# Attention scores from single float32 queries and keys in place of stacked fp16 parts

## The edit

Keys and queries are kept in float32, once. At the start ScalarE packs one copy of each head's columns out of the repeated weights, so a projection is one product of 128 columns. VectorE writes the keys four times (`k_sel`), each copy with the rows of the heads of the other groups zeroed, and for layer 0 adds the bias, loaded by four small transfers (`k_col`), in the same instruction. ScalarE copies the queries (`qT`). Scores are contracted in float32 over 32 rows (four heads, of which three are zeroed): for the maxima one product of 512 columns per strip in place of four fp16 ones of 128. A strip now holds four consecutive heads, so `probs_times_v` writes the column strip `g` and runs over four strips in turn.

```diff
@@ loads, on the queue of SyncE
-            sp.dma_start(q_bias[:, :], t["q_bias"]).then_inc(bias_loaded, 16)
+            sp.dma_start(q_bias[:, :].rearrange("p (h d) -> p h d", h=HEADS), once(t["q_bias"])).then_inc(bias_loaded, 16)
+            for g in range(GROUPS):
+                sp.dma_start(k_col[STRIP * g:STRIP * (g + 1), :],
+                             t["consts"][:, 130 + g:131 + g].rearrange("(j r d) o -> j r d o", j=GROUPS, r=PARTS)[:, 0, :, :],
+                             allow_slow_non_contiguous=True).then_inc(k_col_loaded, 16)
             sp.dma_start(wide[:, :], t["wide"].partition_broadcast(128)).then_inc(wide_loaded, 16)
             sp.dma_start(proj1[:, :], t["proj1"]).then_inc(later_loaded, 16)
@@ VectorE
-            def bias_k(b):
...
-                nc.vector.tensor_tensor(k_full[:, b, :, :], ps_k[0][b].rearrange("p (g s) -> p g s", g=GROUPS),
-                                        k_bias.unsqueeze(2).broadcast_to([128, GROUPS, 128]), ALU.add).then_inc(k_kept, 1)
-            def split_k(l, b):
...
-                nc.vector.scalar_tensor_tensor(k_stack[:, l, b, :, :], k_hi[:, b, :, :], k_minus, k_full[:, b, :, :],
-                                               ALU.mult, ALU.add).then_inc(k_split, 1)
-            def split_q(l, b):
...
+            def group_rows():
+                dve.wait_ge(consts_loaded, 16)
+                nc.vector.tensor_reduce(in_group[:, :], eye.rearrange("p (s j d) -> p j s d", s=STRIPS, j=GROUPS),
+                                        AX.XY, ALU.add).then_inc(group_made, 1)
+            def select_k(l, b):
+                pair = [128, GROUPS, 128]
+                k = ps_k[l][b].unsqueeze(1).broadcast_to(pair)
+                group = in_group[:, :].unsqueeze(2).broadcast_to(pair)
+                dve.wait_ge(group_made, 1)
+                dve.wait_ge(k_made, BATCHES * l + b + 1)
+                if l:
+                    nc.vector.tensor_tensor(k_sel[:, l, b, :, :], k, group, ALU.mult).then_inc(k_selected, 1)
+                else:
+                    dve.wait_ge(k_col_loaded, 16 * GROUPS)
+                    nc.vector.scalar_tensor_tensor(k_sel[:, l, b, :, :], k, k_col[:, :], group,
+                                                   ALU.add, ALU.mult).then_inc(k_selected, 1)
@@ ScalarE: round_k, round_q, keep_k go; pack_k(0), pack_q(0) stand first, pack_k(1), pack_q(1) around keep_v
+            def pack_k(l):
...
+                nc.scalar.activation(wk[l].rearrange("p (h d) -> p h d", h=HEADS), once((proj0, proj1)[l][:, 0:S]),
+                                     ACT.Copy).then_inc(wk_packed, 1)
...
+            def keep_q(l, b):
                 act.wait_ge(q_made, BATCHES * l + b + 1)
+                nc.scalar.activation(qT[:, b, :], own[:, b, 0:128], ACT.Copy).then_inc(q_done, 1)
@@ TensorE: project_k, project_q and bias_q are one product each
-                for g in range(GROUPS):
-                    last = nc.tensor.matmul(out[:, 128 * g:128 * g + 128], wk[l][:, 128 * g:128 * g + 128], ctxT[:, b, :],
-                                            start=True, stop=True, skip_group_check=True)
-                last.then_inc(k_made, 1)
+                nc.tensor.matmul(out, wk[l], ctxT[:, b, :], start=True, stop=True, skip_group_check=True).then_inc(k_made, 1)
@@ scores_for_max
-                for g in range(GROUPS):
-                    for j in range(2):
-                        rows = slice(STRIP * (2 * u + j), STRIP * (2 * u + j + 1))
-                        last = nc.tensor.matmul(unit_scores[MAX_PAIR[l][n]][:, j, g, :], q_stack[rows, b, g, :], k_stack[rows, l, b, g, :],
...
+                for j in range(2):
+                    rows = slice(STRIP * (2 * u + j), STRIP * (2 * u + j + 1))
+                    last = nc.tensor.matmul(unit_scores[MAX_PAIR[l][n]][:, j, :, :], qT[rows, b, :], k_sel[rows, l, b, :, :],
...
@@ scores_for_exp
-                        nc.tensor.matmul(out, k_stack[rows, l, b, g, :], q_stack[rows, b, g, :],
+                        nc.tensor.matmul(out, k_sel[rows, l, b, g, :], qT[rows, b, :],
@@ probs_times_v
-                for g in range(GROUPS):
-                    for j in range(2):
+                for j in range(2):
+                    for g in range(GROUPS):
                         strip = 2 * u + j
-                        last = nc.tensor.matmul(own[STRIP * strip:STRIP * (strip + 1), b, 128 * g:128 * g + 128],
-                                                v_one[:, l, b, STRIPS * g + strip, :], probs[:, n % 2, GROUPS * j + g, :],
+                        last = nc.tensor.matmul(own[STRIP * g:STRIP * (g + 1), b, 128 * strip:128 * strip + 128],
+                                                v_one[:, l, b, GROUPS * strip + g, :], probs[:, n % 2, GROUPS * j + g, :],
                                                 start=True, stop=True, skip_group_check=True,
-                                                tile_position=(0, STRIP * strip))
+                                                tile_position=(0, STRIP * g))
```

More of the change, by code:

```diff
@@ L51, in gated_cross_attention_stack @@
         wide = sb("wide", [128, t["wide"].shape[0]])
-        q_bias = sb("q_bias", [1, t["q_bias"].shape[1]])
+        q_bias = sb("q_bias", [1, D])
+        k_col = sb("k_col", [128, 1])
         proj1 = sb("proj1", [128, t["proj1"].shape[1]])
@@ L61, in gated_cross_attention_stack @@
         S = GROUPS * 128
-        wk, wq, wv = ([p[:, lo:hi] for p in (proj0, proj1)] for lo, hi in ((0, S), (S, 2 * S), (2 * S, 2 * S + D)))
-        eye, q_minus, k_minus = consts[:, 0:128], consts[:, 128:129], consts[:, 129:130]
-        k_bias, gate_w = consts[:, 130:130 + GROUPS], consts[:, 130 + GROUPS:130 + GROUPS + EXPERTS]
+        wk, wq = ([sb(f"{name}{l}", [128, D])[:, :] for l in range(LAYERS)] for name in ("wk", "wq"))
+        once = lambda w: w.rearrange("p (h r d) -> p h r d", h=HEADS, r=PARTS)[:, :, 0, :]
+        wv = [p[:, 2 * S:2 * S + D] for p in (proj0, proj1)]
+        eye, gate_w = consts[:, 0:128], consts[:, 130 + GROUPS:130 + GROUPS + EXPERTS]
         max_rows = consts[:, 130 + GROUPS + EXPERTS:130 + GROUPS + EXPERTS + GROUPS]
@@ L87, in gated_cross_attention_stack @@
         xnT = sb("xnT", [128, BATCHES, 128])
[L88 to L92, removed]
+        in_group = sb("in_group", [128, GROUPS])
+        k_sel = sb("k_sel", [128, LAYERS, BATCHES, GROUPS, 128])
+        qT = sb("qT", [128, BATCHES, 128])
         v_one = sb("v_one", [128, LAYERS, BATCHES, HEADS, STRIP])
@@ L156, in gated_cross_attention_stack @@
         unit_scores = [pairs[:, p, :, :].rearrange("p j (g k) -> p j g k", g=GROUPS) for p in range(3)]
-        ps_k = [[pairs[:, 0, 0, :], pairs[:, 1, 0, :]], [pairs[:, 2, 1, :], pairs[:, 2, 0, :]]]
+        ps_k = [[pairs[:, 0, 0, 0:128], pairs[:, 1, 0, 0:128]], [pairs[:, 2, 1, 0:128], pairs[:, 2, 0, 0:128]]]
         ps_v = [pairs[:, 2, 0, TOKENS * l:TOKENS * (l + 1)].rearrange("p (b d) -> p b d", b=BATCHES) for l in range(LAYERS)]
@@ L175, in gated_cross_attention_stack @@
             sem("consts_loaded"), sem("wide_loaded"), sem("bias_loaded"))
+        k_col_loaded, group_made, wk_packed, wq_packed = (
+            sem("k_col_loaded"), sem("group_made"), sem("wk_packed"), sem("wq_packed"))
         later_loaded, ffn_loaded, experts_loaded, out_stored = (
@@ L184, in gated_cross_attention_stack @@
             sem("xnT_done"))
[L185 to L188, removed]
+        k_made, k_selected, v_made, v_done, v1_done = (
+            sem("k_made"), sem("k_selected"), sem("v_made"), sem("v_done"), sem("v1_done"))
+        q_made, q_done = sem("q_made"), sem("q_done")
         max_scores, max_done, neg_hi, neg_done, max_turned, maxT_done = (
@@ L351, in normalise @@
                                         ALU.subtract, ALU.mult).then_inc(xn_done, 1)
-            def bias_k(b):
+            def group_rows():
                 dve.wait_ge(consts_loaded, 16)
-                dve.wait_ge(k_made, b + 1)
-                nc.vector.tensor_tensor(k_full[:, b, :, :], ps_k[0][b].rearrange("p (g s) -> p g s", g=GROUPS),
-                                        k_bias.unsqueeze(2).broadcast_to([128, GROUPS, 128]), ALU.add).then_inc(k_kept, 1)
-            def split_k(l, b):
-                dve.wait_ge(k_hi_done, BATCHES * l + b + 1)
-                nc.vector.scalar_tensor_tensor(k_stack[:, l, b, :, :], k_hi[:, b, :, :], k_minus, k_full[:, b, :, :],
-                                               ALU.mult, ALU.add).then_inc(k_split, 1)
-            def split_q(l, b):
[L366 to L369, removed]
+                nc.vector.tensor_reduce(in_group[:, :], eye.rearrange("p (s j d) -> p j s d", s=STRIPS, j=GROUPS),
[12 more added lines that the diff above has]
+                                                   ALU.add, ALU.mult).then_inc(k_selected, 1)
             def bias_v():
@@ L623, in _ @@
             eye_bf16()
+            group_rows()
             normalise(0, 1)
-            bias_k(0)
-            split_k(0, 0)
```

(92 more changed lines are left out.)

## The computation

```python
def attention(q, k, v, Wq, bq, Wk, bk, Wv, bv, Wo, bo, mask=0):      # layer 1: no biases, additive mask
    qh, kh, vh = (split_heads(t @ W + b) for t, W, b in ((q, Wq, bq), (k, Wk, bk), (v, Wv, bv)))
    scores = einsum('bhqd,bhkd->bhqk', qh, kh) / sqrt(8) + mask
    return merge_heads(softmax(scores, -1) @ vh) @ Wo + bo

x = x + tanh(g_xattn[0]) * attention(layernorm(x), ctx, ctx, ...)          # layer 0
x = x + tanh(g_ffn[0])   * mixture(layernorm(x))     # 8 experts, best 2, silu(h1) * h2, all float32
x = x + tanh(g_xattn[1]) * attention(layernorm(x), ctx, ctx, ..., mask)    # layer 1
x = x + tanh(g_ffn[1])   * ternary_ffn(layernorm(x)) # weights to -1, 0, 1; activations to 8 bits
```

## Baseline

| | |
|---|---|
| time, median of 3 runs | 97.69 us (97.54 to 97.77) |
| span in the profiled execution | 91.7 us on core 0, the slowest; 89.8 to 91.7 us over the cores |
| time of the profiled execution itself | not listed with this profile; its span stands 6.0 us under the median time |
| TensorE products busy | 74.1 us (81%), 697 instructions |
| VectorE busy | 58.3 us (64%) |
| ScalarE busy | 39.1 us (43%) |
| GpSimd busy | 18.7 us (20%) |
| HBM read | 5.88 MB, nearly all in the first 28 us |

### Profiler output for the unedited kernel

The page is one execution under the profiler, slowest core; times in us unless marked ns, Lnnn a source line. Parts: engine busy times, 40 slices in busy tenths (PEclk is TensorE's granted clock), DMA queues, the critical chain, the costliest instruction groups (busy, mean ns, idle before and its releaser), DMA issues.

```text
span 91.7 us, 1891 instructions; the slowest of 8 cores (89.8 to 91.7 us)
## 1 busy us (share of the span) xinstructions
PE 74.1 (81%) x697; PEld 57.4 (63%) x698; DVE 58.3 (64%) x177; ACT 39.1 (43%) x82; POOL 18.7 (20%) x33
## 2 busy tenths in 40 slices
PE   5905999999889869999999999688999984705380
PEld 2205899889656749999999999536564662301130
DVE  0042333984968977977986556987738266469951
ACT  0500403297973657333332467631642452824140
POOL 7342078100007220020002009912000020020000
PEclk9999999999999999999999999999999999655555
DMA  1975998988620000000000000000000000000001
GB/s 10 259 163 154 307 343 234 308 247 258 212 76 0 7 0 4 0 0 4 0 7 0 0 0 7 0 0 0 0 0 7 4 0 0 0 0 0 7 0 57
DMA packets 5275, 6.13 MB, mean 67 GB/s; under 512 B 401, under 2 KB 4625, under 8 KB 5138
## 3 DMA queue, kind: packets, MB, share of 16 engines
q1 hardware_dynamic: 4834, 5.42, 20.2%
q10 hardware_dynamic: 432, 0.59, 2.9%
HBM read 5.88 MB, written 0.13 MB: 66 GB/s over the span
## 4 chain that ended last, share of the span: by engine, by line
PE 50%; DVE 16%; issue 10%; POOL 8%; DMA 7%; ACT 6%; POOLq 1%; SPq 0%; DVEq 0%; ACTq 0%
PE pairs L1126 13%; DMA ctxT_sb<-in_ctxT 7%; PE pairs L996 6%; PE own L1004 6%; POOL masked_sb L298 5%; PE pairs L1143 4%; PE own L983 3%; PE pairs L1026 3%; DVE neg_max_sb L394 3%; PE own L1143 2%; ACT probs_sb L833 2%; PE pairs L1109 2%; PE pairs L1041 2%; POOL rstd_sb L262 1%; PE own L1079 1%
## 5 line engine op out<-in xcount | busy, mean ns | idle before, releaser
L1126 PE MATMUL pairs<-xn2T_sb,w_sb 128*128 128x128 f32 x128 | 16.8, 279 | 0.0
L1126 PEld LDWEIGHTS pairs<-xn2T_sb,w_sb 128*128 128x128 f32 x128 | 15.3, 192 | 0.3
L868 ACT ACTIVATE silu_sb<-pairs 128x256 f32<-128x256 f32 x16 | 6.1, 383 | 9.1 <-PE pairs L1126 9.0
L996 PE MATMUL pairs<-ctxT_sb,proj_sb 128*128 128x128 f32 x32 | 6.3, 358 | 3.3 <-DMA ctxT_sb<-in_ctxT 3.3
L394 DVE TENSOR_REDUCE neg_max_sb<-pairs 128x8 f32<-128x1024 f32 x6 | 7.2, 1223 | 1.7 <-PE pairs L1041 1.7
L996 PEld LDWEIGHTS pairs<-ctxT_sb,proj_sb 128*128 128x128 f32 x32 | 5.5, 261 | 4.3 <-DMA ctxT_sb<-in_ctxT 4.2
L1079 PE MATMUL own<-probs_sb,v_one_sb 128*32 128x128 f32 x128 | 7.6, 276 | 0.7 <-ACT probs_sb L833 0.6
L262 POOL TENSOR_TENSOR rstd_sb<-var_eps_sb,minus_half_sb 128x1 f32<-128x1 f32 x4 | 2.2, 550 | 26.3 <-DVE var_eps_sb L449 26.3
L1079 PEld LDWEIGHTS own<-probs_sb,v_one_sb 128*32 128x32 f32 x128 | 6.1, 109 | 1.8 <-ACT probs_sb L833 1.4
L531 DVE TENSOR_TENSOR hidden_sb<-silu_sb,pairs 128x256 f32<-128x256 f32 x16 | 6.7, 417 | 0.7 <-ACT silu_sb L868 0.3
L298 POOL TENSOR_TENSOR masked_sb<-plain_scores_sb,mask_scaled_sb 128x512 f32<-128x512 f32 x4 | 5.0, 1268 | 6.0 <-ACT plain_scores_sb L822 6.0
(11 more groups left out here) (143 smaller groups left out, 141.8 us busy)
## 6 DMA issues: line engine op xcount, KB each, us to landing
w_sb<-in_w12T SPq DMA_DIRECT2D x1, 2048.0 KB, 16.0
w_sb<-in_w3T SPq DMA_DIRECT2D x1, 1024.0 KB, 17.3
proj_sb<-in_proj SPq DMA_DIRECT2D x1, 576.0 KB, 7.8
proj_sb<-in_proj ACTq DMA_DIRECT2D x2, 256.0 KB, 4.3
w_gu_sb<-in_gate_upT SPq DMA_DIRECT2D x1, 512.0 KB, 8.1
w_dn_sb<-in_w_downT SPq DMA_DIRECT2D x1, 256.0 KB, 11.0
wide_sb<-in_wide SPq DMA_DIRECT2D x1, 130.0 KB, 7.0
x_sb<-in_x SPq DMA_DIRECT2D x1, 128.0 KB, 3.7
```

The lines of the kernel that those rows point to most:

```text
L868: nc.scalar.activation(silu[:, n % 2, :, :], ps_up12[n % 2][:, 0, :, :], ACT.Silu).then_inc(silu_done, 1)
L996: last = nc.tensor.matmul(out[:, 128 * g:128 * g + 128], wk[l][:, 128 * g:128 * g + 128], ctxT[:, b, :], start=True, stop=True, skip_group ...
L1126: last = nc.tensor.matmul(ps_up12[n % 2][:, half, k, :], w12[:, e, at:at + 128], xn2T[:, b, :], start=True, stop=True, skip_group_check=True)
```

## Expected

The prediction took an order of waits, not one engine, to bound the kernel. First stage +1.5, experts +0.3, last batch +1.1 and a slow TensorE in the opening about 0.4 summed to +3.3 us: 101.0 us, range 97.0 to 104.5.

## Measured

Run time went up by 12.4%.

The kernel after takes 109.51 us (109.22 to 110.09), the kernel before beside it 97.62 us: ratio 1.1243, interval 1.1133 to 1.1353, slower. In three later sets of runs, on three chips, the kernel before took 93.05, 92.92 and 93.22 us. In the second of these the unchanged kernel after took 109.9 us: ratio 1.1814, interval 1.173 to 1.1898. So it is the kernel before that stood 4.6 us higher in the first comparison; its profile has a span of 91.7 us, like the runs at 93, and no profile shows what held it at 97.6.

A forecast was written before the change was run, and what follows sets the result against it.

The forecast's parts named there:

- The sign: Whole kernel: slower, chance 0.75, against faster 0.20 and within 0.2% 0.05.
- The clock term: Opening: an unfilled TensorE may stay at the first projections' slow rate, 0.26 us an instruction against 0.11; adds about 0.4 us.
- a unit of the exponentials: Float32 scores for the exponentials: 1.2 us taken, between 0.9 if strips overlap and 1.8 if not; fp16 about 0.45.
- the two units of the maxima of the last batch entry: Last batch's scores for the maxima: 0.42 us together before, 1.8 to 2.1 us in float32, so +1.5 us.
- The sum: All stages: first stage +1.5, experts +0.3, last batch +1.1, slow TensorE in the opening about 0.4; +3.3 us.
- the opening's four units: First stage, before the first values' product: 0.5 to 0.7 us longer each, about +2.5 us, less 1 for slack and earlier work.
- the experts' two: Experts' stage: two score units take 1.1 us, the query projection gives back 0.7; +0.3 us.
- the maxima and one unit of the exponentials: Last batch: maxima +1.5, first exponentials' unit +0.7, projection and split give back 0.8, values' product 0.3; +1.1 us.
- up to the experts: First stage: about +2.5 us for four longer score units, less 1 for slack and earlier work; +1.5 us.
- 0 to -1 us: First stage: removed projections and splits save little, as the copy at 21.62 us stays behind loads; four transfers issued ahead.
- The way to the other side: Whole kernel: float32 strips overlap fully, splits and projections shorten the opening, load waits were slack; 95.5 us, faster's chance 0.20.

## Looking back

### Why the prediction was wrong

It foresaw 101.0 us (97.0 to 104.5) and "slower"; the kernel took 109.51 us. The sign was right, the size was not: 3.3 us were foreseen, and 11.9 measured beside the kernel before in the first comparison, 17.0 in the later one, from which the shares below are taken.

**The main cause: float32 score products, run at half of TensorE's clock for the first 41 to 48 us.** The opening of the changed kernel, with fewer products and new waits, lost the clock, and the products that the change made longer then ran at 1.2 GHz. Two single steps back give its two factors, against a kernel before of 93 us and a kernel after of 109.9 us. With the keys and queries in fp16 and all else left, the kernel took 97.11 us: 12.8 us less (0.139 of the kernel before, by the ratios). With the float32 products left and only products of zeros added in TensorE's waits of the opening, which kept the clock up, it took 101.07 us: 8.8 us less. The two overlap, because a product that is long at the full rate is twice as long at half. In spans: 90.6 us is typical of the kernel before. With the opening's projections issued four times and a few products of zeros in it, the one core that kept the full rate with fp16 keys and queries took 87.0 us (3.6 saved), and one that kept it with float32 took 96.0 (9.0 added by float32 alone). With single projections and more zeros the float32 kernel took 98.3 us on average, and without the zeros, at half rate, 103.4 to 108.0 (5 to 10 added).

**The clock term was the worst miss.** The prediction said that an unfilled TensorE in the opening "may stay at the slow rate" and set 0.4 us for it. It named the mechanism and priced only the opening. The half rate lasted past the opening through the whole first attention: on core 4 the granted clock is 0.50 from 12 to 44 us, though TensorE is busy 9.93 of 10 us between 24 and 34. Worth 8.8 us. That the float32 products are not needed for it is shown by the fp16 form with the same thin opening: there too the experts' first eight instructions took 1.91 us and the third group 0.89 on core 0, and all eight cores were at half rate until 34 us. That the opening decides is shown by the zeros, which stand in the opening alone. Its long waits (on core 0 1.38 us for the copy of the queries and 1.89 for the packed weights of layer 1) are new with the change. What it costs is shown inside one execution of a kernel with fourfold projections and a few zeros: the one core that stayed at half rate behind a wait of 2.05 us ended at 111.7 us, the seven others at 96.0 to 99.2. Six of those waited there too, 0.59 to 2.33 us, and kept the full rate or had it back soon, so the wait's length alone does not decide. With zeros in the waits all the way through the opening, no core fell for more than some 7 us, and all ended within 1.8 us of each other. The Trainium skill ("TensorE: Matmul & The Clock Gate", section "What's actually happening") says that the slow clock is the default and activity releases it; the opening of the kernel before agrees (2.08 us for eight instructions in its first key projections, 1.09 by 17 us). It also says that the gate follows how busy the engine has been; the trace differs, as an engine busy 99% of a stretch stayed at 0.50, and the measurement decides. In the kernel after the clock came back around the start of the experts: on five cores within their first products (1.91, 1.71, then 0.89 us on core 0), on three just ahead of them (0.99 us for the first eight).

**The size of one float32 unit was about right, that of two maxima units was not.** Foreseen were 1.2 us for a unit of the exponentials and 1.8 to 2.1 us for the two units of the maxima of the last batch entry. At the full rate a pair of strips takes 0.28 + 0.06 us, so a unit of the exponentials 1.36. One unit of the maxima alone (four instructions of 512 columns, two strips) took 1.06 us, but the two that follow each other in the last batch (eight instructions, all four strips) took 1.08 together, where the kernel before took 0.35: 0.7 us more and not the 1.5 foreseen. The strips run side by side in full here; that one instruction of 512 columns then lasts 0.53 us, where the experts' rate of 0.11 us for 128 columns would make 0.44, is worked out from these figures. The Trainium skill ("TensorEngine Tiling (Array Packing)", section "Key Properties") says that tiles run matmuls in parallel; the trace agrees, 1.08 us for four strips against 1.06 for two. The sum also took 0.5 to 0.7 us more for each unit of the opening, where its own unit sizes give 0.7 to 0.8.

**The count of units on the path was too small.** The sum took the opening's four units, the experts' two, and in the last batch the maxima and one unit of the exponentials. It left out both units for the exponentials of the second batch entry in layer 0, the second one of that entry in layer 1, and both of layer 1's first entry. They stand on TensorE ahead of the output projection or of the last maxima, and the chain of the kernel after runs through them (33.5 to 39.4 us, 74.6 to 77.9 and 85.6 to 88.8 us). Between the second entry's turned maxima and the first output added to x the kernel before takes 2.69 us, the kernel after 4.57. With the clock up by zeros, the float32 kernel is still 7.9 us above the kernel before, where the sum without its clock term said 2.9. By stages, as means over the cores: up to the experts 3.6 us more (foreseen 1.5), from there to the first turned maxima of layer 1 1.2 (0.3), and from there to the first output added to x 3.1 on the cores that kept the clock (1.1).

**The opening was not spared.** It was right that the first exponentials wait for the weight sums on ScalarE and these for the w_gu and w_dn loads. But the loads were taken to cost nothing more: "0 to -1 us". The four small transfers ahead of them moved the issue of w_dn from 6.53 to 9.10 us, and the copy of the first turned maxima went from 21.62 to 22.57 us although TensorE and VectorE had less to do there. Leaving the four out, with the key bias, gave 107.37 us: 2.1 us less by the ratios, with TensorE still at half rate when the experts began.

**The way to the other side** (strips overlap fully, shorter opening, 95.5 us) did not occur. The strips did overlap, but a float32 unit is still dearer than an fp16 one (1.36 us against about 0.45), and even with the clock up by zeros the experts began at 36.0 to 38.2 us, where the kernel before began them at 32.6 to 34.2.

What stays open: why the kernel before took 97.6 us in the first comparison and 93 in the later ones; why the clock came back ahead of the experts on three cores and within them on five; and what part the missing products have in the fall of the clock, and what part the new waits, which no run here separates.

### What to carry to other kernels

When a change takes work off TensorE at the start, look at the rate that it will have for everything that follows, not only at the stage that gets shorter: compare the durations of one known instruction along the chain, and on all cores. Count every unit of a stage that becomes longer, also those that stand in TensorE's queue ahead of another entry's short step. If the clock is lost, try products of zeros in the waits, and look at every core: with some waits left open, one core that fell (111.7 us, the others 96.0 to 99.2) set the time.

### What was not expected of the hardware

- TensorE stayed at the 1.2 GHz level for 32 us (12 to 44 us of core 4) with a busy share of up to 99%.
- A wait of 2.05 us was followed by a fall of the clock and over 30 us at half rate on one core, while another kept the full rate behind a wait of 2.33 us in the same execution; spans of one program in it lay between 96.0 and 111.7 us.
- 44 more products of zeros in the opening (6 at its start, 10, 16 and 12 later) took 8.8 us off the time.
- Eight float32 instructions of 512 columns over all four 32-row strips took 1.08 us, four of them over two strips 1.06.
